# Values in front of PV, inner masks copied by ScalarE, the result added by GpSimd, and the masked inner rows in two pieces

### Which function is being tuned?

```python
x = x + attention(layernorm(x))          # 16 heads of 8 channels
#   attn = softmax((q @ k.T + q . dist_emb[clip(r - l, -64, 8) + 64]) / sqrt(8));  out = attn @ v @ Wo.T + bo
x = x + experts(layernorm(x))            # one of 8 experts, picked by argmax of the logits
#   sel = argmax(logits); rw = sigmoid(max(logits)); xs = x * (rw * (sel == e))
#   out += (xs @ w_up[e].T) * silu(xs @ w_gate[e].T) @ w_down[e].T        (inner width 64)
```

### Which lines change?

- The values of i1 are made ahead of the experts' number and of PV, no longer behind PV. They go to the bank MX0 in place of PO, VS gets a third buffer, and the turn of x goes ahead of the last score chunk.
- The inner masks MH are no longer four comparisons on VectorE but two copies of MK on ScalarE, one for each half of the partitions.
- On VectorE both transposes of PV stand between the two halves of XM; before, the first stood ahead of XM's first half; the layer-norm statistics of i3 go to the front of the step, around the max cut, and x is loaded one step earlier for it.
- HM's two pieces stand behind maxima 5 and 6, in place of both behind maxima 6; down's two tiles stand on either side of a max chunk.
- The result: ScalarE copies down's sum out of PSUM to Y, and GpSimd adds X2. Before, one VectorE addition did both.
- The spreading of the queries into QA is two instructions in place of one, with an exponential between them.
- The written-out start is reordered in the same sense; the written-out end keeps the inner masks and results on VectorE.

```diff
@@ -153,7 +153,7 @@
         K4 = [sb(f"K4{p}", [P, NG, LK], F16) for p in range(3)]
         Z = [sb(f"Z{p}", [P, 4, NG, L], F16) for p in range(3)]
         R = [sb(f"R{p}", [P, NH, L // 4, 4], F16) for p in range(3)]
-        VS = [sb(f"VS{p}", [P, NT, NH, QR], F32) for p in range(2)]
+        VS = [sb(f"VS{p}", [P, NT, NH, QR], F32) for p in range(3)]
         MXR = sb("MXR", [P, NT, P], F32)
         MN = sb("MN", [P, QR], F32)
...
@@ -318,7 +319,7 @@
             return (SC[0] if ends(bt) else BC) if half == 1 else PO
         def v_bank(bt):
-            return BC if bt.b < 2 else PO
+            return BC if bt.b < 2 else PO if bt.b == 2 else MX[0]
         def wo_bank(bt):
             return SC[1] if ends(bt) else BB
...
@@ -693,7 +697,7 @@
                     for rt in range(NT):
                         for j in range(4):
                             h = 4 * (2 * half + gg) + j
-                            last = mm(pv_bank(bt, half)[32 * j:32 * j + 32, L * gg:L * gg + L], VS[bt.par][:, rt, h, :],
+                            last = mm(pv_bank(bt, half)[32 * j:32 * j + 32, L * gg:L * gg + L], VS[bt.b % 3][:, rt, h, :],
                                       PT[:, rt, h, :], start=rt == 0, stop=rt == NT - 1,
                                       skip_group_check=True)
                 last.then_inc(s_pv_full, 1)
@@ -704,8 +708,10 @@
                 if bt.b == 1:
                     pe.wait_ge(s_k4, 4)
                     pe.wait_ge(s_rtmp, 6)
-                elif bt.b > 1:
+                elif bt.b == 2:
                     pe.wait_ge(s_ot, bt.by(-2).count(2, 1))
+                elif bt.b > 2:
+                    pe.wait_ge(s_tr, bt.by(-1).count(NCH, NCH - 1))
                 for t in range(NT):
                     last = three(v_bank(bt)[:, D * t:D * t + D], lambda s: XT[bt.par][:, s, P * t:P * t + P],
                                  lambda s: W16[:, s, WV:WV + D], True, True)
@@ -798,6 +804,16 @@
                 down_tile(bt, 0)
                 down_tile(bt, 1).then_inc(s_dn_full, 1)
+            def down_half(bt, t):
+
+                if not bt.there():
+                    return
+                if t == 0:
+                    pe.wait_ge(s_hm, bt.count(2, 2))
+                last = down_tile(bt, t)
+                if t == 1:
+                    last.then_inc(s_dn_full, 1)
+
             def down_last(t):
                 pe.wait_ge(s_hm, xl.count(2, 2 * t + 2))
                 down_tile(xl, t).then_inc(s_dn_full, 1)
...
@@ -899,13 +915,13 @@
                 i2, i1, i0, m1, m2 = [Batch(trip, u + k) for k in (2, 1, 0, -1, -2)]
                 score_chunk(m1, 14)
+                x_turn(i2)
                 score_chunk(m1, 15)
-                x_turn(i2)
+                values(i1)
                 experts(m2)
                 max_turn(i0)
                 pv(m1, 0)
                 pv(m1, 1)
-                values(i1)
                 gate_up(m2, 0)
                 project_qk(i2)
                 gate_up(m2, 1)
@@ -929,8 +945,9 @@
                 score_chunk(i0, 7)
                 max_chunk(i1, 8)
                 score_chunk(i0, 8)
-                down(m2)
+                down_half(m2, 0)
                 max_chunk(i1, 9)
+                down_half(m2, 1)
                 x2_turn(m1)
                 score_chunk(i0, 9)
                 max_chunk(i1, 10)
...
@@ -1133,17 +1149,17 @@
                      q_bank(bt, half)[:, :].rearrange("p (g l) -> p g l", g=2),
                      ACT.Copy).then_inc(s_qd, 1)
-            def spread_queries(bt):
+            def spread_queries(bt, s):
                 if not bt.there():
                     return
                 if bt.b == 2:
                     act.wait_ge(s_qzero, 2)
-                else:
+                elif s == 0:
                     act.wait_ge(s_qad[1 - bt.par], bt.by(-3).half(32, 32))
-                act.wait_ge(s_qk16, bt.count(2, 2))
-                copy(QA[:, :, :, 0:L].rearrange("p s a (x z) -> p s a x z", z=4)[:, :, :, :, 0],
-                     QK16[:, :, 0:L].rearrange("p s (x a) -> p s a x", a=4), ACT.Copy).then_inc(s_qa, 1)
+                act.wait_ge(s_qk16, bt.count(2, s + 1))
+                copy(QA[:, s, :, 0:L].rearrange("p a (x z) -> p a x z", z=4)[:, :, :, 0],
+                     QK16[:, s, 0:L].rearrange("p (x a) -> p a x", a=4), ACT.Copy).then_inc(s_qa, 1)
             def load_m(bt):
                 if not bt.there():
@@ -1215,12 +1231,12 @@
                 if not bt.there():
                     return
-                if bt.b < 2:
-                    act.wait_ge(s_ones, 2)
+                if bt.b < 3:
+                    act.wait_ge(s_ones, (2, 2, 3)[bt.b])
                 act.wait_ge(s_v_full, bt.count(1, 1))
-                if (due := bt.by(-2).count(2, 2)) is not None:
+                if (due := bt.by(-3).count(2, 2)) is not None:
                     act.wait_ge(s_pv_full, due)
-                copy(VS[bt.par][:, :, :, 0:C],
+                copy(VS[bt.b % 3][:, :, :, 0:C],
                      v_bank(bt)[:, 0:NT * D].rearrange("p (t h c) -> p t h c", t=NT, c=C), ACT.Copy).then_inc(s_v, 1)
             def norm1(bt):
@@ -1276,6 +1292,18 @@
                 act.wait_ge(s_eid_full, bt.count(1, 1))
                 copy(EIDL if ends(bt) else EID[:, :], gate_bank(bt)[:, 0:L], ACT.Copy).then_inc(s_eid, 1)
+            def hidden_masks(bt):
+
+                if not bt.there():
+                    return
+                act.wait_ge(s_mk, bt.count(NE, NE))
+                if (due := bt.by(-1).count(2, 2)) is not None:
+                    act.wait_ge(s_hm, due)
+                for a in range(2):
+                    rows = slice(NI * a, NI * a + NI)
+                    copy(MH[rows, :, :], MK[rows, :, :].rearrange("p (e a) l -> p a e l", a=2)[:, a],
+                         ACT.Copy).then_inc(s_mh, 2)
+
             def weight_tanh(bt):
                 if not bt.there():
                     return
@@ -1291,6 +1319,17 @@
                     act.wait_ge(s_guf, due)
                 act.wait_ge(s_rex, bt.count(2, 1))
                 copy(RP1[:, :], REX[:, :], ACT.Copy, scale=0.5, bias=0.5).then_inc(s_rex, 1)
+
+            def result(bt):
+
+                if not bt.there():
+                    return
+                act.wait_ge(s_dn_full, bt.count(1, 1))
+                prev = Batch(bt.trip, bt.off - 2)
+                if (due := prev.half(16, 16)) is not None:
+                    act.wait_ge(s_y[prev.par], due)
+                copy(Y[bt.par][:, :, :], BB[:, 0:NT * D].rearrange("p (t d) -> p t d", t=NT),
+                     ACT.Copy).then_inc(s_yc, 1)
             def hidden_high(bt):
@@ -1333,6 +1372,7 @@
                 turned_x1(i2)
                 load_m(i0)
                 values(i1)
+                hidden_masks(m2)
                 qk(i2)
                 gates_scale(m2)
                 gate_tanh(m2)
@@ -1343,12 +1383,14 @@
                 turned_h(m2)
                 exps(i0, 4)
                 exps(i0, 5)
-                spread_queries(i2)
+                spread_queries(i2, 0)
                 exps(i0, 6)
+                spread_queries(i2, 1)
                 norm2(m1)
                 exps(i0, 7)
                 exps(i0, 8)
                 turned_x2(m1)
+                result(m2)
                 exps(i0, 9)
                 norm1(i3)
                 exps(i0, 10)
...
@@ -1722,15 +1766,23 @@
                 for s in range(2):
                     hidden_mask_of(s)
+            def hidden_mask_second(bt):
+
+                if bt.there():
+                    hidden_mask_of(1)
+
             def hidden_mask_of(s):
                 v.tensor_tensor(HM[:, s, :, :], HT[:, s:s + 1, :].to_broadcast([P, NE // 2, L]),
                                 MH[:, :, :], ALU.mult).then_inc(s_hm, 1)
             def hidden_mask_first(bt):
+                if not bt.there():
+                    return
                 dve.wait_ge(s_ht, bt.count(1, 1))
                 dve.wait_ge(s_mh, bt.count(NE // 2, NE // 2))
-                dve.wait_ge(s_dn_full, bt.by(-1).count(1, 1))
+                if (due := bt.by(-1).count(1, 1)) is not None:
+                    dve.wait_ge(s_dn_full, due)
                 hidden_mask_of(0)
             def attended(bt):
...
@@ -1832,6 +1885,8 @@
                 dve.wait_ge(s_eid, bt.count(1, 1))
                 if (due := bt.by(-1).count(2, 2)) is not None:
                     dve.wait_ge(s_xm, due)
+                if (due := bt.by(-1).count(NE // 2, NE // 2)) is not None and not ends(bt):
+                    dve.wait_ge(s_mh, due)
                 for e in range(NE):
                     v.tensor_scalar(MK[:, e, :], EIDL if ends(bt) else EID[:, :], float(e), None, ALU.is_equal).then_inc(s_mk, 1)
@@ -1851,12 +1906,13 @@
             def step_all(trip, u):
                 i3, i1, i0, m1, m2 = [Batch(trip, u + k) for k in (3, 1, 0, -1, -2)]
+                ln1_stats(i3)
                 max_cut(i0)
                 max_scale(i0)
```

(74 more changed lines are left out.)

### Where does the old version spend its time?

One profiled execution on the slowest core, in us unless ns is written; L12 is line 12 of the kernel. 1 busy time (PEld: TensorE's weight loads), 2 busy tenths in 40 slices (PEclk: granted clock), 3 DMA queues, 4 the chain that ended last, 5 costly groups with the idle time before them and its releaser, 6 DMA issues.

```text
span 438.5 us, 18766 instructions
## 1 busy us (share of the span) xinstructions
PE 405.5 (92%) x7827; PEld 355.0 (81%) x7827; DVE 362.6 (83%) x966; ACT 263.3 (60%) x554; POOL 171.8 (39%) x306
## 2 busy tenths in 40 slices
PE   8898888999999999999999999999999999999856
PEld 3797777897979898897979798888979797988625
DVE  4888475898998888888988988888989979988775
ACT  7555566384848577484848586684848484656221
POOL 4669334270616253351717153442607160311010
PEclk9999998999999999999999999999999999999988
DMA  8311929358492919376584929284765739100000
GB/s 264 119 27 47 254 47 261 58 183 161 143 202 95 223 50 258 66 226 120 171 173 142 201 71 232 53 241 97 220 124 187 147 107 209 31 4 14 7 8 25
DMA packets 84276, 57.76 MB, mean 132 GB/s; under 512 B 7776, under 2 KB 76256, under 8 KB 84064
## 3 DMA queue, kind: packets, MB, share of 16 engines
q1 hardware_dynamic: 82848, 56.51, 50.9%
q10 hardware_dynamic: 1344, 0.06, 0.3%
HBM read 31.31 MB, written 24.77 MB: 128 GB/s over the span
## 4 chain that ended last, share of the span: by engine, by line
PE 57%; DVE 30%; issue 7%; ACT 4%; POOL 1%; DMA 1%; DVEq 0%; POOLq 0%; ACTq 0%
PE MX L558 10%; DVE MXR L1698 10%; PE SC L558 8%; PE MX L564 6%; PE SC L564 6%; DVE XM L1848 5%; DVE MK L1836 4%; PE BA L536 3%; PE BA L537 3%; PE BA L538 3%; ACT PT L1102 2%; DVE OT L1656 2%; PE BB L536 2%; DVE MH L1712 2%; PE BB L538 2%
## 5 line engine op out<-in xcount | busy, mean ns | idle before, releaser
L1698 DVE TRANSPOSE_TENSOR_REDUCE MXR<-MX 128x16 f32<-128x512 f32 x256 | 176.6, 704 | 38.4 <-PE MX L564 33.6
L1102 ACT ACTIVATE PT<-SC 128x512 f32<-128x512 f32 x248 | 142.0, 601 | 36.8 <-PE SC L564 34.0
L558 PE MATMUL MX<-Z,K 128*128 128x128 f16 (+1 forms) x1056 | 103.0, 218 | 7.8 <-DVE MXR L1698 3.4
L558 PE MATMUL SC<-Z,K 128*128 128x128 f16 x992 | 96.5, 218 | 1.7 <-ACT PT L1102 1.3
L558 PEld LDWEIGHTS MX<-Z,K 128*128 128x128 f16 x1056 | 65.1, 98 | 16.5 <-DVE MXR L1698 11.4
L564 PE MATMUL MX<-R,TZ 128*128 128x64 f16 x1354 | 69.7, 192 | 0.0
L558 PEld LDWEIGHTS SC<-Z,K 128*128 128x128 f16 x992 | 62.5, 98 | 6.1 <-ACT PT L1102 4.5
L564 PE MATMUL SC<-R,TZ 128*128 128x64 f16 x1270 | 65.5, 192 | 0.0
L2034 POOL TENSOR_SCALAR OC<-OC 128x256 f16<-128x256 f32 x14 | 5.7, 408 | 135.4 <-DVE OC L1681 135.4
L564 PEld LDWEIGHTS MX<-R,TZ 128*128 128x128 f16 x1354 | 56.8, 97 | 0.0
L564 PEld LDWEIGHTS SC<-R,TZ 128*128 128x128 f16 x1270 | 53.5, 98 | 0.0
(11 more groups left out here) (277 smaller groups left out, 872.1 us busy)
## 6 DMA issues: line engine op xcount, KB each, us to landing
turned_q<-QA SPq DMA_DIRECT2D x28, 512.0 KB, 4.4
R<-turned_q SPq DMA_DIRECT2D x56, 256.0 KB, 5.6
K<-wide_k SPq DMA_DIRECT2D x14, 384.0 KB, 6.5
flat_q<-QK SPq DMA_DIRECT2D x28, 128.0 KB, 2.0
Z<-flat_q SPq DMA_DIRECT2D x56, 64.0 KB, 3.7
wide_k<-QK SPq DMA_DIRECT2D x14, 192.0 KB, 2.0
XF<-in_x SPq DMA_DIRECT2D x16, 128.0 KB, 4.4
XB<-in_x SPq DMA_DIRECT2D x16, 128.0 KB, 4.3
```

What stands on the lines that cost most here:

```text
L558: last = mm(o[:, :, split:QR], keys_of, moving[:, :, split:QR], start=g == 0 and not split, stop=g == NG - 1 and not groups, skip_group_ch ...
L1102: copy(PT[:, rt, :, QR * lb:QR * lb + QR], score_bank(bt, n)[:, :].rearrange("p (h l) -> p h l", h=NH), ACT.Exp, scale=SCALE).then_inc(s_e ...
L1698: v.tensor_reduce(MXR[:, rt, :].rearrange("p (j g b) -> p g j b", j=4, b=8)[:, :, :, lb], MX[n % 2][:, :].rearrange("p (h l) -> p h l", l= ...
```

### How long did it take before?

| what | before |
|---|---|
| median of 3 runs | 440.52 us (439.08 to 441.63) |
| profiled execution, its own time | 440.31 us |
| its span, first to last instruction | 438.5 us |
| granted TensorE clock, mean | 0.988 |
| TensorE matmul busy | 405.5 us, 92% |
| VectorE busy | 362.6 us, 83% |
| ScalarE busy | 263.3 us, 60% |
| GpSimd busy | 171.8 us, 39% |
| chain that ended last | PE 57%, DVE 30%, issue 7%, ACT 4% |

### Did it help?

Run time went down by 0.6%.

The changed kernel takes 438.55 us (437.21 to 441.06, 20 runs) beside 441.66 us for the kernel before in the same runs (20 runs): a ratio of 0.994, with a 95% interval of 0.9924 to 0.9956. It is faster by 3.1 us. The forecast was 433.0 us with a range of 427 to 438.5, so the direction was right and the gain about 40% of what was forecast.

What follows compares the result with a forecast made beforehand. The prediction took TensorE and VectorE to bound the kernel in turn where the change acts. From 440.5 us it took 2 us at the step's border and 5.5 us among the maxima, giving 433.0 us, range 427 to 438.5.

Steps and rivals of the forecast that it cites:

- the border: Around PV and gate/up: MH off VectorE and values moved ahead gain about 2 us of the 5.3 us wait.
- the relief of VectorE among the maxima: Among the max chunks: less VectorE work and idle time gains 5.5 us, half of the 11.4 us of weight-load waits.
- into an idle moment: On VectorE: the 0.44 us of layer-norm statistics leave the maxima for a time when VectorE idles.
- The bound of 3.0 us for the two mask copies: On ScalarE: at most 1.5 us each, falling into idle stretches of 3.47 and 2.05 us.
- a little: On ScalarE: the result copy, about 0.38 us, falls among the exponentials and may give back some unsized time.
- the other side: Late ScalarE copies make score chunks wait, 0.38 us lost in each of 13 steps: about 445.5 us; slower's chance 0.07.

Runs made afterwards that it cites:

- the border's changes alone: Changed kernel with statistics, masked inner rows, down, result and queries' spreading put back as before: 432.96 us beside 440.07 for the kernel before, ratio 0.9849.
- the relief alone: Changed kernel with values, turn of x, MH and PV's first transpose put back as before: 446.94 us beside 440.07 for the kernel before, ratio 1.014.

### Why was the prediction wrong in size and right in direction?

The main cause of the measured outcome: the reordered border of the step gains 7.1 us (432.96 beside 440.07 us with the border's changes alone), and the relief of VectorE among the maxima, which was to gain most, takes about 4 us of that back (438.55 beside 441.66 us with both, so 3.1 us are left; a step is 23.66 us without the relief and 24.05 us with it). The forecast was 2 us for the border and 5.5 us for the relief. The border came out 5.1 us better than that and the relief about 9.5 us worse, so it is partly luck that the sum still had the right sign. The step that failed is the relief's 5.5 us, half of a row of waits that did not fall; the border's term was mis-sized as well.

1. **The border was to give about 2 us; it gives 7.1.** The forecast took this from the 5.3 us that gate/up waits for the masked rows. It held that the values ahead of the max turn delay the masks by 0.3 us, and that the second half of the masked rows, now behind both transposes, makes TensorE wait. But the values delay PV as well, and beside PV the masks come only 0.12 us later: 0.42 us after PV's start in the kernel before (174.20 and 173.78 us), 0.54 us with the border's changes alone (196.00 and 195.46 us). And the second half of the masked rows starts earlier, 4.36 us after PV's start (199.82 us) where it was 4.73 us (178.51 us), since the 0.87 us of MH are gone. There was also more to gain than the wait. In the kernel before, 0.72 us lie between the values' first matmul and gate/up's (177.38 to 178.10 us): 0.33 us of matmuls (six starts 0.055 us apart) and 0.39 us of waiting for the masked rows. The forecast counted only part of the wait and nothing of the matmuls. With the border's changes all of it goes: gate/up starts 3.59 us after PV, not 4.32.

2. **The values cost nearly nothing in their new place.** From the first max chunk to the next PV, TensorE takes 16.60 us before and 16.65 us with the border's changes alone, although the values now lie in this stretch. Both before and with these changes PV starts 0.10 us after ScalarE's last exponential ends (197.94 and 198.04 us before, 195.36 and 195.46 us with them), and the values fill the time in which TensorE would wait for it. The turn of x fills such a wait too: the last score chunk started 0.41 us behind the one before it (196.28 and 196.69 us), and with the turn between them it starts 0.44 us behind (193.66 and 194.10 us). The forecast counted the values as a delay and not as a filler.

3. **The border needed both the values' move and the masks'.** With MH on VectorE and the values in front, the kernel took 440.43 beside 441.16 us, no difference that can be told; with MH on ScalarE and the values behind PV, 437.1 beside 441.16 us. The new order of the masked rows was in both. TensorE's path (PV, values, gate/up) and VectorE's path (masks, masked rows) both end at gate/up. To shorten one of them is worth only what it was longer by.

4. **The relief of VectorE among the maxima was to give 5.5 us; it gives nothing.** The forecast took half of the 11.4 us in which weight loads wait for the maxima. These waits did not fall, they rose to 17.0 us, while VectorE got 8.8 us less to do; with the border's changes alone, in a kernel 7.1 us faster, they rose as well, to 14.6 us, so the total of this row does not follow the time. Nor was VectorE's relief one of the maxima: in all it was busy 362.6 us before, 354.1 us with the border's changes alone and 353.8 us with everything, so nearly all of the 8.8 us is MH's. Three stretches of the step say why nothing came. From the first reduction to the sixth's end VectorE is busy without a break, and the change takes nothing out of that run: it lasts 5.01 us before (182.16 to 187.17) and 5.00 us after (181.43 to 186.43). Behind it 0.44 us of statistics went out, but 0.66 us of masked inner rows came in ahead of the seventh reduction. So TensorE's ninth max chunk, which waits for that reduction, comes later, 7.07 us behind the first (180.70 to 187.77) where it was 6.85 us (181.44 to 188.29). Down now finds its masked inner rows ready 0.42 us ahead, where it was 0.06 us, and yet starts no sooner: 8.01 us behind the first max chunk, where it was 8.02 us (181.44 to 189.46). From down's start to the thirteenth max chunk TensorE had no wait to lose: it takes 4.48 us before (189.46 to 193.94) and 4.54 us after (188.71 to 193.25). The two down tiles apart only moved VectorE's idle time to the next reduction.

5. **The statistics' new place was taken to be idle; it is idle only where MH is gone.** The forecast moved them "into an idle moment" at no cost. VectorE did idle there, 0.70 us ahead of the max cut, but behind it stand the masks that gate/up waits for. With the relief alone, MH still on VectorE, the kernel took 446.94 beside 440.07 us: the masks start 0.80 us behind PV where it was 0.42 us, gate/up 4.68 us where it was 4.32 us, and that is 0.36 us of the 0.51 us that the step grew by. With the border's changes in place the same statistics cost 0.07 us a step there. These shares are read from traces; no run moved the statistics alone.

6. **ScalarE's mask copies fit, as forecast; its result copy was priced too low.** The bound of 3.0 us for the two mask copies held (2.12 us), in a stretch where ScalarE is idle. The result's 0.38 us was to give "a little" back. It stands ahead of two exponentials and the layer norm, in a stretch in which ScalarE works without a break, and delays a score chunk by 0.22 us in each step. Two runs show it. With the result put back on VectorE, 0.4 us more for that engine in each step, the kernel took 435.8 beside 440.07 us; with the layer norm one exponential later and the copy left where it is, 435.63 beside 440.07 us. The steps were 23.81 and 23.83 us, where the changed kernel's is 24.05. This is in part the mechanism that the forecast named for the other side, score chunks that wait behind a late copy; it happened, at about 0.24 us a step and not 0.38, and the border's gain outweighed it.

7. **What remains of the relief.** With the result back on VectorE the step is 0.15 us longer than with the border's changes alone (23.81 and 23.66 us). 0.07 us of it is there by gate/up's second half (5.76 and 5.69 us behind the max cut), where the aggregate of the statistics stands ahead of the masks, and 0.06 us more come between down and the thirteenth max chunk. The split of the masked inner rows, of down and of the queries' spreading were not run apart from each other, so these parts are not assigned to one of them. The Trainium skill, page "Perfetto Trace Analysis", section "Optimizing Scalar/DVE Operations", says that breaking up instructions may let work end sooner when VectorE or ScalarE are not saturated and cause gaps on other engines. Here VectorE was 83% busy; the masked inner rows did end sooner, 7.59 us behind the first max chunk where it was 7.96 us, but down started at 8.01 us where it was 8.02 us.

### What carries over to other kernels?

Price a relief of one engine by the stretch in which another waits for it, not by the total of a wait row: ask whether the work taken out lies ahead of that wait, in the unbroken run that ends in it, what takes its place there, and who waits behind the place that it is moved to. When two engines' paths meet in one stage, shorten both, and put what is moved into a place where its engine waits anyway. A copy given to the engine with the lowest share is not free; place it by that engine's local order, and try the order alone first, since one swapped line was here worth as much as moving the work back (435.63 and 435.8 us).

### What did the runs show of the hardware?

A small VectorE instruction on 16 elements per partition (LIX) took 0.14 us in the kernel before, and 0.57 us and 0.71 us in the changed kernel and in the one with the layer norm later. Its row in the kernel before, and in the changed one:

```profile
195.68 0.14 DVE L1799 SCALAR_TENSOR_TENSOR LIX<-LLT,SMALL 128x16 f32<-128x16 f32 x1
```

```profile
195.25 0.57 DVE L1852 SCALAR_TENSOR_TENSOR LIX<-LLT,SMALL 128x16 f32<-128x16 f32 x1
```

GpSimd's addition in the changed kernel:

```profile
195.07 0.72 POOL L2147 TENSOR_TENSOR XBB<-XB,BO 128x256 f32<-128x256 f32 x1
```

In both long cases a GpSimd addition began shortly before it and ended within 0.03 us of it: 195.79 and 195.82 us in the changed kernel, 193.88 and 193.91 us in the other. In the kernel before, the addition had ended by 195.54 us. By these three cases the small instruction stands still until GpSimd's addition is over. The Trainium skill, page "SBUF — State Buffer", section "SBUF: two separate sides", has it so: a VectorE instruction with two inputs in SBUF and a GpSimd instruction that reads SBUF share ports under an exclusive lock, and the second to start waits for the first to end; the traces here agree. In the changed kernel TensorE did not wait for it: its max turn follows the matmuls before it without a gap (197.10 and 197.21 us). With the relief of VectorE alone the small instruction took 0.57 us too, in a run of VectorE with hardly a break up to the masks, and there the max turn waited for the last reduction, 2.4 us in 11 waits; so it may have a share in that kernel's 6.9 us, which no run shows.
